# Loading each sequence's expert outputs once the tiles with its rows have landed, into a buffer of its own

**Trace summary.** One profiled execution on the slowest core, in us unless ns is written; L12 is line 12 of the kernel. 1 busy time (PEld: TensorE's weight loads), 2 busy tenths in 40 slices (PEclk: granted clock), 3 DMA queues, 4 the chain that ended last, 5 costly groups with the idle time before them and its releaser, 6 DMA issues.

```text
span 549.4 us, 15952 instructions
## 1 busy us (share of the span) xinstructions
PE 448.8 (82%) x4657; PEld 394.1 (72%) x4657; DVE 425.9 (78%) x1380; ACT 359.6 (65%) x805; POOL 301.2 (55%) x307
## 2 busy tenths in 40 slices
PE   7661189989999999985988985799988999999800
PEld 3551079879898988962788975598877999999800
DVE  8988778778798897627998998689975777777624
ACT  4897368768787787752307653688776888888700
POOL 1277877777777455550000577767677745545520
PEclk9555589999999999998797997799999999999955
DMA  8434645334434333206200111444344443232148
GB/s 262 148 108 113 163 100 100 100 95 91 84 76 80 66 56 56 59 6 229 78 0 1 36 51 53 89 85 83 89 105 105 90 68 69 52 67 59 29 156 302
DMA packets 94563, 50.27 MB, mean 91 GB/s; under 512 B 81902, under 2 KB 84720, under 8 KB 94484
## 3 DMA queue, kind: packets, MB, share of 16 engines
q1 hardware_dynamic: 85396, 32.31, 25.6%
q0 software_dynamic: 9088, 16.94, 11.2%
HBM read 17.25 MB, written 23.24 MB: 74 GB/s over the span
## 4 chain that ended last, share of the span: by engine, by line
PE 30%; SPq 23%; DVE 22%; issue 9%; DMA 8%; ACT 5%; POOL 1%; POOLq 0%; ACTq 0%; DVEq 0%
SPq L366 8%; PE bank L1308 5%; PE bank L1310 5%; PE bank L1309 5%; SPq L376 3%; SPq L370 3%; DMA yin<-y 3%; SPq L356 3%; DVE wst L1092 3%; SPq L373 3%; PE bank L1328 3%; PE bank L1329 3%; PE bank L1330 2%; DVE xres L977 2%; DMA xt_t<-rows 2%
## 5 line engine op out<-in xcount | busy, mean ns | idle before, releaser
L457 POOL DMA_INDIRECT y<-yout,meta x156 | 162.1, 1039 | 102.7 <-ACT yout L594 64.7
L439 POOL DMA_INDIRECT rows<-rows,slot_i x128 | 137.1, 1071 | 121.8 <-DVE slot_i L807 82.8
L1092 DVE SCALAR_TENSOR_TENSOR wst<-bank,bias,wst 128x256 f32<-128x256 f32 x312 | 148.5, 479 | 67.3 <-ACT wst L576 66.1
L1308 PE MATMUL bank<-xt_t,w1h 128*128 128x256 f16 x624 | 172.5, 276 | 30.2 <-DVE w2l L854 15.7
L576 ACT ACTIVATE wst<-bank,bias 128x256 f32<-128x256 f32 x312 | 145.5, 474 | 57.6 <-PE bank L1310 33.2
L1309 PE MATMUL bank<-xt_t,w1h 128*128 128x256 f16 x624 | 172.3, 276 | 0.0
L1310 PE MATMUL bank<-xt_t,w1l 128*128 128x256 f16 x624 | 172.2, 276 | 0.0
L1328 PE MATMUL bank<-w2h,wst 128*128 x624 | 122.3, 219 | 1.0 <-DVE wst L1098 0.8
L1330 PE MATMUL bank<-w2h,wst 128*128 x624 | 119.9, 219 | 0.0
L1329 PE MATMUL bank<-w2l,wst 128*128 x624 | 119.9, 219 | 0.0
L1098 DVE TENSOR_TENSOR wst<-wst 128x512 f16<-128x512 f32 x156 | 107.6, 690 | 5.6 <-ACT wst L584 5.4
(11 more groups left out here) (205 smaller groups left out, 512.1 us busy)
## 6 DMA issues: line engine op xcount, KB each, us to landing
yin<-y SPq DMA_DIRECT2D x16, 512.0 KB, 4.7
wst<-in_w_t SPq DMA_DIRECT2D x8, 512.0 KB, 5.3
y<-yout,meta POOLq DMA_INDIRECT x156
rows<-padrow SPq DMA_DIRECT2D x18, 130.0 KB
xres<-in_x SPq DMA_DIRECT2D x8, 256.0 KB, 5.1
wst<-in_w_t SPq DMA_DIRECT2D x8, 256.0 KB, 5.9
rows<-rows,slot_i POOLq DMA_INDIRECT x128, 2.5
out<-xres SPq DMA_DIRECT2D x4, 512.0 KB, 7.0
```

The costliest lines, as they stand in the source:

```text
L439: pool.indirect_dma_start(out=rows_dram[f], out_offset=bass.IndirectOffsetOnAxis(ap=slot_i[:, k, f, g, t:t + 1], axis=0), in_=rows[:, k, g ...
L457: pool.indirect_dma_start(out=y_dram[f], out_offset=bass.IndirectOffsetOnAxis(ap=meta_i[:, t % METAS, r, 0:1], axis=0), in_=yout[:, t % OU ...
L1092: V.scalar_tensor_tensor(act[:, j, :], up_bank(f, t, j)[:, SLOT:], bias[:, t % STEP, HB + j:HB + j + 1], gate[:, j, :], ALU.add, ALU.mult) ...
L1308: T.matmul(o, w1h[:, bass.ds(at, P)], xt_t[:, t % STEP, 0, :], start=True, stop=False)
```

**Starting point.**

| | before |
|---|---|
| time, median of 3 | 551.58 us |
| the profiled execution, span | 549.4 us |
| PE busy | 448.8 us (82%) |
| DVE busy | 425.9 us (78%) |
| ACT busy | 359.6 us (65%) |
| POOL busy | 301.2 us (55%) |

**Task.**

```python
def ffn(x):                                # 8 experts, the best 2 of each token
    logits = x @ router_w.T + router_b
    topk_val, topk_idx = top_k(logits, 2)
    weights = softmax(topk_val)
    # per expert: h1, h2 = split(x @ w1.T + b1); (silu(h1) * h2) @ w2.T + b2
    return sum over the 2 chosen experts of weight * expert(x)

def lru(x):                                # x_t = Lambda * x_(t-1) + B u_t, along the 1024 tokens
    xs = associative_scan(...)
    return (xs @ C.T).real + D * x

x = x + 0.5 * ffn(layernorm(x))
x = x + lru(layernorm(x))
x = x + 0.5 * ffn(layernorm(x))
```

**Change tried.** VectorE works out for the first three sequences (`LATE` is 3) how many tiles must have landed before all rows of the sequence are in `y` (`tiles_needed`), while the tiles run. GpSimd counts landed tiles: after the writes of tile t are issued it waits for those of tile t-1 and raises `s_landed`. SyncE waits for that count sequence by sequence, and the fourth sequence waits for all 39. Each sequence has its own buffer: the first two keep `yin`; the others use, in the first layer, the arena that holds the experts' activations, and in the second layer `xn` and `xnt`, so the third also waits for TensorE's last product (`s_down`).

```diff
+        def yin_of(f, g):
+            if g < 2:
+                return yin[:, g, :, :, :]
+            if f == 0:
+                half = arena[:, (g - 2) * TOPK * SEQ:(g - 1) * TOPK * SEQ]
+                return half.rearrange("p (k t d) -> p k t d", k=TOPK, t=GT)
+            return xn[:, :, :, :] if g == 2 else xnt[:, 0:2, :].rearrange("p k (t d) -> p k t d", t=GT)
...
         @block.sync
...
                 if f == 0:
                     sp.wait_ge(s_turn, 1)
-                for t in range(NTILE - OUTS, NTILE):
-                    sp.wait_ge(s_ysent[t % OUTS], 32 * (sent_before(f, t, OUTS) + 1))
+                sp.wait_ge(s_done, f + 1)
                 for g in range(BATCH):
-                    n = f * BATCH + g
-                    if n >= 2:
-                        sp.wait_ge(s_x1, n - 1)
+                    if g < LATE:
+                        tiles = sp.value_load(done_i[0:1, f, g:g + 1], min_val=1, max_val=2 * NTILE)
+                        sp.wait_ge(s_landed, tiles)
+                    else:
+                        sp.wait_ge(s_landed, (f + 1) * NTILE)
+                    if g == 2:
+                        sp.wait_ge(s_down, (f + 1) * NTILE)
                     for k in range(TOPK):
-                        sp.dma_start(yin[:, n % 2, k, :, :],
+                        sp.dma_start(yin_of(f, g)[:, k, :, :],
                                      y_dram[f].rearrange("(k b p t) d -> k b p t d", k=TOPK, b=BATCH, p=P)[k, g])\
-                            .then_inc(s_yin[n % 2][k], 16)
+                            .then_inc(s_yin[g][k], 16)
...
         @block.gpsimd
...
             def send_y(f, t, n):
                 pool.wait_ge(s_yout, n(1))
-                pool.sem_inc(s_ygo, 1)
...
+            def landed(f, t):
+                pool.wait_ge(s_ysent[t % OUTS], 32 * (sent_before(f, t, OUTS) + 1))
+                pool.sem_inc(s_landed, 1)
...
                 def tile(t, n, dma):
                     send_y(f, t, n)
...
+                    if t > 0:
+                        landed(f, t - 1)
 
                 expert_tiles(f, tile)
+                landed(f, NTILE - 1)
...
         @block.vector
...
             def tile_table(n, seqs):
...
+                if seqs == BATCH:
+                    V.tensor_scalar(needed_i[:, :, :], counts.rearrange("p (g c) e -> p c g e", c=2)[:, 1, 0:LATE, :],
+                                    float(SLOT - 1), None, ALU.add)
...
             def recurrence_tables():
+                yield from tiles_needed(0)
...
+            def tiles_needed(f):
+                yield from linked(V.tensor_scalar(needed_i[:, :, :], needed_i[:, :, :], SLOT.bit_length() - 1, None,
+                                                  ALU.logical_shift_right))
+                yield from linked(V.tensor_copy(needed[:, :, :], needed_i[:, :, :]))
+                for g in range(LATE):
+                    ins = V.tensor_tensor(lacks[:, g, :, :], whole[:, 1:HALVES, :],
+                                          needed[:, g, :].unsqueeze(1).to_broadcast([P, HALVES - 1, NE]), ALU.is_lt)
+                yield from linked(ins)
+                yield from linked(V.tensor_reduce(lacking[:, :, :], lacks[:, :, :, :], AX, ALU.max))
+                until = first[:, 2 * NE:HALVES * NE + 1:NE]
+                yield from linked(V.tensor_tensor(lacking[:, :, :], lacking[:, :, :],
+                                                  until.unsqueeze(1).to_broadcast([P, LATE, HALVES - 1]), ALU.mult))
+                yield from linked(V.tensor_reduce(done[:, :], lacking[:, :, :], AX, ALU.max))
+                V.tensor_scalar(done_i[:, f, :], done[:, :], first[:, NE:NE + 1], float(f * NTILE),
+                                ALU.max, ALU.add).then_inc(s_done, 1)
...
             def add_outputs(f, g):
-                    dve.wait_ge(s_yin[n % 2][k], 16 * (n // 2 + 1))
-                    ins = V.tensor_tensor(xres[:, g, :, :], xres[:, g, :, :], yin[:, n % 2, k, :, :], ALU.add)
+                    dve.wait_ge(s_yin[g][k], 16 * (f + 1))
+                    ins = V.tensor_tensor(xres[:, g, :, :], xres[:, g, :, :], yin_of(f, g)[:, k, :, :], ALU.add)
...
             def late_sequence():
...
                 yield from tile_table(2, BATCH)
+                yield from tiles_needed(1)
                 yield 99
                 yield from tile_list(2, 1, KNOWN, NTILE)
```

More of the change, by code:

```diff
@@ L143, in macaron_block @@
         pad_i = sb("pad_i", [P, 2, NE], I32)
+        needed_i = sb("needed_i", [P, LATE, NE], I32)
+        needed = sb("needed", [P, LATE, NE])
+        lacks = sb("lacks", [P, LATE, HALVES - 1, NE])
+        lacking = sb("lacking", [P, LATE, HALVES - 1])
+        done = sb("done", [P, LATE])
+        done_i = sb("done_i", [P, 2, LATE], I32)
         padrow = sb("padrow", [P, 2, ROWW])
@@ L229, in macaron_block @@
         s_yout = sem("s_yout")
-        s_ygo = sem("s_ygo")
+        s_landed = sem("s_landed")
+        s_done = sem("s_done")
         s_ysent = [sem(f"s_ysent{i}") for i in range(OUTS)]
-        s_yin = [[sem(f"s_yin{i}_{k}") for k in range(TOPK)] for i in range(2)]
+        s_yin = [[sem(f"s_yin{g}_{k}") for k in range(TOPK)] for g in range(BATCH)]
         s_x1 = sem("s_x1")
```

**Predicted.** It took waits through GpSimd's last writes, their landing, SyncE's load and VectorE's add to bound both seams, not TensorE. Sum: 551.6 - 7 (first seam) - 9.6 (second) + 0.5 (added work) = 535.5; predicted 535 us, range 530.5 to 540.

**Effect.** Faster: a run takes 3.2% less time than it did.

The changed kernel takes 534.28 us, the median of four runs (533.42 to 535.13), against 551.41 us before, measured beside it (median of four). The ratio is 0.968 with a 95% interval of 0.9655 to 0.9706. The profiled execution has a span of 531.7 us where the one before has 549.4: 17.7 us less.

The account below looks back on a forecast made before the run.

Parts of the forecast that it names:

- All three early sequences wait for about tile 36 of 39: First layer's end: with about three of 39 tiles empty, the first three sequences wait for about tile 36, not much less.
- the reason given: Experts are probably uneven, and a sparse expert's only tile comes last in the list of tiles.
- The release comes when the next tile's writes have been issued: End of first layer's tiles: the first load starts near 239.9 us instead of at 246.31, 6.4 us earlier.
- The likeliest value given was 7: Gain at the end of the first layer's tiles: 7 us, range 5 to 9.
- TensorE's warming products run until 253.8 and the transposes can move by 5.6 us, with somewhat more: After the first layer's tiles: first transposes at 259.43 move by 5.6 us, somewhat more behind them without TensorE idling.
- GpSimd's count costs well under 1 us at each end: At the end of each layer's tiles, GpSimd's counting of landed tiles costs well under 1 us.
- 0.5 us for the added work: Added to the forecast sum, beside some ten small VectorE operations per layer under TensorE's shadow and GpSimd's count.
- Issue, landing and two adds after the last landing, the stores bunched behind, 9.6 us won: Program end: only the fourth sequence remains after 527.65; last add ends about 535.0 instead of 545.3; 9.6 us gained.
- The 0.7 us for bunched stores: Program end: the four stores bunch behind the fourth sequence's load, giving back 0.7 us.
- The way to a slower kernel: GpSimd's wait for the previous tile's writes stretches all 78 tiles by 0.35 us: 27 us lost, about 562 us; slower: 0.03.

**Why the prediction was right, and where two terms were off.**

**The cause of the gain.** The change saves 17.1 us by the timed medians because the loads of the first three sequences no longer wait for the landing of the last, empty tiles. Early release alone, with two shared buffers, gave 533.76 us, as fast as the whole change (534.28; the ratios to the kernel before are 0.9694 and 0.968). Separate buffers alone, with the wait for all tiles, gave 546.72 us, where the kernel before took 549.73. The buffers are worth 3 us only when all loads come at once; with the early release they add nothing that was measured. The gain falls at two places, called seams here: the end of the first layer's tiles and the end of the program.

**"All three early sequences wait for about tile 36 of 39."** Right, though the reason given was not quite it. The reference's routing of these inputs fills 36 tiles in the first layer and 35 in the second. Experts 1, 2 and 5 get fewer than 256 rows in all (177, 229 and 186 in the first layer), so their only tiles are listed with those that the last half sequence adds. They are not the last of these: by the reference's routing the rows of the first two sequences lie in the first 31 tiles of the first layer, and those of the third in the first 35. But the kernel counts to the end of the tiles that a half sequence adds, and so waits for all 36 (35 in the second layer). Its count thus distinguishes full tiles from empty ones here, and not one sequence from another. In the trace, no early load is issued before that point.

**"The release comes when the next tile's writes have been issued", 6.4 us at the first seam.** This term was too small. I had put the release at 239.9 us, where the second of those writes ends. The load was issued at 235.81, while the first of them, begun at 235.60, was still in progress. Against the kernel before, whose tiles ended 1.54 us later in its profiled run, that is 2.55 us earlier than forecast. GpSimd's queue of instructions had passed both writes and raised the count before the engine worked on them; in the second layer the load came at 504.76, before the next tile's first write began (504.95). The first add came 8.9 us earlier (10.43 - 1.54), and 8.4 us of that reached the second layer's last tiles (9.93 - 1.54). The likeliest value given was 7, the range 5 to 9.

**"TensorE's warming products run until 253.8 and the transposes can move by 5.6 us, with somewhat more."** Right in kind, and not what bound. The transposes moved from 259.43 to 252.13 us, straight behind those products. In the windows of TensorE the first row is before the change, from the transposes on, and the second is after it:

```profile
259.00:263.00 4.00, 2.38 (x9) 0.50 0.48 132
```

```profile
252.00:254.00 2.00, 1.18 (x11) 1.00 0.07 27
```

The columns are window, busy time, granted clock, DMA share and GB/s. Before, TensorE stood idle for 5.59 us after its warming products and the clock was down to 0.50, the 1.2 GHz level; now the transposes run straight behind the products, at 1.00. The following product of the recurrence took 3.69 us instead of 5.95. VectorE's chain of adds and statistics, which set the pace, did not wait for it in either kernel.

**"GpSimd's count costs well under 1 us at each end."** The sum held 0.5 us for the added work, and nothing for what the early loads and adds do to GpSimd's last writes. This is what failed at the second seam. The interval to look at runs from the begin of the writes of tile 36, the first without rows in the second layer, to the load of the fourth sequence (before, the first load). With all loads held until every tile had landed, so that the count stands alone, it took 12.73 us, and 12.77 before the change: the count alone is free. With early loads and adds it took 15.50 us, 2.73 more. These windows show all engines from that point on; the first row is before the change and the second after it (the last three columns are granted clock, DMA share and GB/s):

```profile
514.00:521.00 7.00, 6.54 (x96) 5.99 (x93) 3.97 (x8) 4.98 (x13) 3.71 (x4) 1.00 0.02 4
```

```profile
504.00:511.00 7.00, 6.91 (x101) 6.49 (x99) 5.29 (x10) 5.39 (x14) 3.66 (x4) 1.00 0.73 255
```

The DMA engines went from 4 to 255 GB/s, and a write of a tile without rows landed in 5.99 us, where the last write of the kernel before took 2.11. Since GpSimd counts landings in order and between its writes, it stood still until that one had landed, but only for 0.84 us where the usual gap is 0.30. The larger part is in the issues themselves. These are rows of GpSimd's timeline in the changed kernel, and of VectorE's below:

```profile
510.31 1.87 POOL L476 DMA_INDIRECT y<-yout,meta  x1 [0.30 <-issue]
513.03 1.55 POOL L476 DMA_INDIRECT y<-yout,meta  x1 [0.84 <-DMA y<-yout,meta]
...
517.53 1.74 POOL L476 DMA_INDIRECT y<-yout,meta  x1 [0.30 <-DMA y<-yout,meta]
```

```profile
517.19 1.23 DVE L1025 TENSOR_TENSOR xres<-xres,xn 128x1024 f32<-128x1024 f32 x1 [0.82 <-DMA xn<-y]
```

The add ends at 518.42, and the issue that begins during it ends 0.85 us later, at 519.27. So it is with each of the 14 issues in the four kernels with early loads in the second layer that begin during such an add and more than 0.1 us before its end: they end 0.85 to 0.87 us after the add. One more began 0.03 us after its add and took the usual 0.98 us; there the add took 1.29 us instead of 1.23. In the changed kernel the stretched issues (1.87, 1.55, 1.05 and 1.74 us) add up to 2.3 us beyond 0.98 us each, and the pause to 0.5; that accounts for the 2.73 us within 0.1. The last write landed 1.11 us after its issue ended (2.85 - 1.74), as before (2.11 - 0.98 = 1.13), so the loads no longer delayed that one.

Two runs bear on it, by one profiled execution of each. With six loads of the same size that nothing reads, and no early adds, each of the last issues took 0.98 us and the interval was longer by only 0.69 us, which is the pause. With the counts after the last needed tile moved behind all writes, there was no pause, two issues were still stretched (1.88 and 1.23 us), and the interval took 13.82 us instead of 15.50. That gain does not show in the medians (533.40 us, ratio 0.9639 with an interval of 0.9567 to 0.9712), and most of it is where the issues happened to fall between the adds. No run shows why an issue waits for an add. The Trainium skill, "DMA: Bandwidth & Descriptors", section "Queues, rings and completion order", says that a semaphore's increment lands only after every earlier write of that DMA engine, across its queues. The 5.99 us agree with that, but no run separates it from plain sharing of bandwidth.

**"Issue, landing and two adds after the last landing, the stores bunched behind, 9.6 us won."** The mechanism holds. From the load to the end of the last add I had forecast 7.35 us (527.65 to 535.0) and the trace has 7.11 (520.45 to 527.56). The 0.7 us for bunched stores did not appear: the span ended 4.14 us after the last add, 4.06 before. So the part after the last landing gave 10.5 us; less the 2.73 us lost before it, the second seam gave 7.8, where 9.6 were forecast.

**The way to a slower kernel**, GpSimd's wait stretching every tile, did not happen: from tile 35 to tile 36 of the second layer the writes start 4.07 us apart before and after (510.81 to 514.88, and 500.88 to 504.95).

The forecast of 535 us thus came out as close as it did by luck: the mechanism at both seams was right, but the first was put 1.4 us too low and the second 1.8 us too high (1.3 with the 0.5 us that the sum took off for the added work), and the two errors nearly cancelled. Some 1.5 us of the 17.7 between the two profiled runs lie before the first seam. Whether they belong to the change is not shown: the kernel with two buffers has the same tiles and was 0.36 us later than before at that point, the kernel with the wait for all tiles 1.12 us earlier.

**What to carry to other kernels.**

Where a loop has a fixed number of turns and the data fills fewer, look at which wait at its end is for empty turns; letting the next stage start at the last full one can be worth more than a second set of buffers. Before adding buffers, ask whether the wait they remove ends last once the earlier release is there. And when loads are moved forward, price what comes with them: here the adds that follow the loads ran beside GpSimd's last writes and stretched their issue, and the loads slowed the landings that GpSimd counts between its writes. Of what the earlier start won, 2.7 us were given back, 0.5 of them by the counting and the rest by stretched issues.

**What the runs showed of the hardware.**

GpSimd's semaphore increments behind its indirect DMAs took effect while those DMAs were only beginning (a load released by one was issued 0.21 us after the first of two 0.98 us writes began). Indirect writes in which every row is skipped still took 2.1 us to land on idle DMA engines, and 4.3 to 6.0 us beside loads of 512 KB (5.99, 4.30 and 5.64 us from the begin of their issue, in three kernels). An indirect write whose issue began while VectorE ran an add of 128x1024 fp32 numbers ended its issue 0.85 us after that add, and took up to 1.88 us instead of 0.98.
